# Five engine programs written straight behind a kernel's opening instead of inside a block

## What was changed

The `Block` is no longer made. The five functions keep their bodies, become ordinary functions, and are called one after another at the end of the kernel, each with its engine, so that each engine's instructions follow directly on the opening, with no branch into them and no meeting behind them.

```diff
--- before.py
+++ after.py
@@ -196,10 +196,7 @@
             g, rest = divmod(p - (GROUP - 1) - LAG - steps, GROUP)
             return g if rest == 0 and 0 <= g < GROUPS else None
 
-        block = stack.enter_context(nc.Block())
-
-        @block.sync
-        def _(sp):
+        def sync_program(sp):
             sp.dma_start(x_row[:, :], x).then_inc(x_in, 16)
             for s in range(CTX_SLOTS):
                 sp.dma_start(stage[:, s, :].bitcast(F32), ctx_in[:, s, :]).then_inc(ctx_arrived[s], 16)
@@ -222,8 +219,7 @@
             sp.dma_start(out_turned, outT[:, :]).then_inc(out_done, 16)
             sp.wait_ge(out_done, 16 * len(DOWN_BLOCKS))
 
-        @block.gpsimd
-        def _(pool):
+        def gpsimd_program(pool):
             nc.gpsimd.memset(ident[:, :], 0.0).then_inc(pool_step, 1)
             pool.wait_ge(pool_step, 1)
             nc.gpsimd.affine_select(out=ident[:, :], in_=ident[:, :], compare_op=ALU.not_equal, fill=1.0,
@@ -242,8 +238,7 @@
                 pool.wait_ge(block_scaled, b + 1)
                 nc.gpsimd.tensor_tensor(x1[:, cols], scaled[:, 0:width], x1[:, cols], ALU.add).then_inc(out_ready, 1)
 
-        @block.tensor
-        def _(pe):
+        def tensor_program(pe):
             pe.wait_ge(ident_ready, 1)
             pe.wait_ge(a_ready, 1)
             for k in range(KT):
@@ -318,8 +313,7 @@
                                        start=(f == 0 and part == 0), stop=(f == FT - 1 and part == 1))
                 mm.then_inc(piece_used, 1)
 
-        @block.scalar
-        def _(act):
+        def scalar_program(act):
             def affine(dst, src, scale, bias):
                 return nc.scalar.activation(dst, src, ACT.Identity, scale=scale, bias=bias)
 
@@ -400,8 +394,7 @@
                     act.wait_ge(h_ready, g + 1)
                     nc.scalar.copy(hid[:, g * GROUP:(g + 1) * GROUP, 0, :], hfull[:, :, :]).then_inc(hid_hi, 1)
 
-        @block.vector
-        def _(dve):
+        def vector_program(dve):
             V = nc.vector
             chain = [0]
 
@@ -616,6 +609,12 @@
                         scale_block(b)
             finish_turned()
 
+        sync_program(nc.sync)
+        gpsimd_program(nc.gpsimd)
+        tensor_program(nc.tensor)
+        scalar_program(nc.scalar)
+        vector_program(nc.vector)
+
 
 def kernel(**inputs):
     import numpy as np
```

## The computation

```python
def fake_quant(x, scale, zp):
    q = jnp.clip(jnp.round(x / scale + zp), 0.0, 255.0)
    return (q - zp) * scale

def xattn(x1, x2):                       # (2, 512, 1024) @ (2, 1024, 1024)
    return fake_quant(x1, x1_scale, x1_zp) @ fake_quant(x2, x2_scale, x2_zp)

def ffn(x):                              # gate_t, up_t: (3584, 1024), down_t: (1024, 3584), int32 in -1..1
    gate_out = x @ (gate_t * gate_s[:, None]).T
    up_out = x @ (up_t * up_s[:, None]).T
    return (silu(gate_out) * up_out) @ (down_t * down_s[:, None]).T

x = x + tanh(g_xattn) * xattn(layernorm(x), ctx_4096)
x = x + tanh(g_ffn) * ffn(layernorm(x))
```

## The kernel as it stood

| | us |
|---|---|
| median of 3 runs (157.15 to 157.8) | 157.32 |
| the profiled execution, its own time | 157.33 |
| its span, first to last instruction, slowest core | 155.2 |
| spans of the 8 cores | 152.8 to 155.2 |

### Profiler output for the unedited kernel

One profiled execution on the slowest core, in us unless ns is written; L12 is line 12 of the kernel. 1 busy time (PEld: TensorE's weight loads), 2 busy tenths in 40 slices (PEclk: granted clock), 3 DMA queues, 4 the chain that ended last, 5 costly groups with the idle time before them and its releaser, 6 DMA issues.

```text
span 155.2 us, 2013 instructions; the slowest of 8 cores (152.8 to 155.2 us)
## 1 busy us (share of the span) xinstructions
PE 93.8 (60%) x673; PEld 61.9 (40%) x673; DVE 89.3 (58%) x207; ACT 79.8 (51%) x117; POOL 5.0 (3%) x12
## 2 busy tenths in 40 slices
PE   0000599117999996565576457644757466757863
PEld 0000334005888885453464346433422122323342
DVE  0287899888999955537456375364644411432342
ACT  3039998228188855436455465355534432433441
POOL 2000030000000000000000000000000000020020
PEclk9999999855899999999999999999999999999999
DMA  3999999999999999999999999999999999999991
GB/s 111 244 296 331 311 344 346 344 329 348 334 344 338 329 340 331 346 329 346 338 340 342 319 336 348 336 315 321 342 346 338 348 341 326 344 322 318 312 332 35
DMA packets 8651, 49.44 MB, mean 318 GB/s; under 512 B 961, under 2 KB 1601, under 8 KB 3650
## 3 DMA queue, kind: packets, MB, share of 16 engines
q1 hardware_dynamic: 8642, 49.32, 94.8%
HBM read 48.80 MB, written 0.52 MB: 318 GB/s over the span
## 4 chain that ended last, share of the span: by engine, by line
DMA 72%; PE 12%; ACT 8%; DVE 4%; issue 2%; SPq 0%; DVEq 0%; ACTq 0%
DMA stage<-in_down 36%; DMA stage<-in_gate_up 30%; PE ps L261 6%; DMA stage<-in_ctx 6%; ACT w L341 3%; PE ps L290 3%; ACT stage L324 2%; PE ps L271 1%; PE ps L315 1%; DVE x_row L572 1%; DVE stats L424 1%; ACT a_q L356 1%; ACT xq L351 1%; ACT aT L361 1%; PE ps L250 1%
## 5 line engine op out<-in xcount | busy, mean ns | idle before, releaser
L341 ACT CAST w<-stage 128x1024 f16<-128x1024 int32 (+5 forms) x52 | 45.5, 880 | 47.3 <-DMA stage<-in_down 24.0
L290 PE MATMUL ps<-xT,w 128*128 128x256 f16 x448 | 53.1, 277 | 20.8 <-ACT w L341 20.0
L470 DVE CAST w<-stage 128x1024 f16<-128x1024 int32 (+5 forms) x52 | 30.7, 591 | 52.1 <-DMA stage<-in_down 27.0
L290 PEld LDWEIGHTS ps<-xT,w 128*128 128x128 f16 x448 | 43.1, 99 | 30.9 <-ACT w L341 13.8
L315 PE MATMUL ps<-w,hid 128*128 128x512 f16 (+1 forms) x112 | 23.8, 354 | 12.8 <-DVE w L470 11.6
L315 PEld LDWEIGHTS ps<-w,hid 128*128 128x128 f16 x112 | 9.7, 98 | 26.9 <-DVE w L470 18.1
L396 ACT ACTIVATE silu<-gate,gs_eff 128x128 f32<-128x128 f32 x28 | 9.7, 393 | 6.4 <-DVE gate L483 6.3
L324 ACT ACTIVATE stage<-stage,x_row,der 128x1024 f32<-128x1024 f32 x8 | 9.5, 1230 | 3.2 <-DMA stage<-in_ctx 3.2
L250 PE MATMUL ps<-ident,a_q 128*128 128x128 f16 x8 | 1.0, 308 | 16.1 <-ACT a_q L356 16.1
L261 PE MATMUL ps<-w,aT 128*128 128x512 f16 x32 | 9.4, 468 | 1.2 <-ACT aT L361 1.2
L483 DVE TENSOR_REDUCE up<-ps 128x256 f32<-128x512 f32 x14 | 9.6, 684 | 0.6 <-PE ps L290 0.4
(11 more groups left out here) (69 smaller groups left out, 41.9 us busy)
## 6 DMA issues: line engine op xcount, KB each, us to landing
stage<-in_gate_up SPq DMA_DIRECT2D x28, 1024.0 KB, 23.6
stage<-in_down SPq DMA_DIRECT2D x7, 1024.0 KB, 27.6
stage<-in_ctx SPq DMA_DIRECT2D x4, 1024.0 KB, 13.2
stage<-in_down SPq DMA_DIRECT2D x5, 768.0 KB, 24.7
stage<-in_down SPq DMA_DIRECT2D x4, 384.0 KB, 18.3
stage<-in_down SPq DMA_DIRECT2D x5, 256.0 KB, 8.0
x_row<-in_x SPq DMA_DIRECT2D x1, 543.5 KB, 6.0
stage<-in_down SPq DMA_DIRECT2D x2, 192.0 KB, 10.2
```

The source lines that it names most:

```text
L290: mm = pe.matmul(ps[:, bank + a, j * 2 * P:(j + 1) * 2 * P], weights[:, a, k, :], xT[:, k, :, :].rearrange("p m c -> p (m c)"), start=(k = ...
L341: nc.scalar.copy(w16[:, p % RING, mine], stage[:, (p + CTX_SLOTS) % STAGE, mine]).then_inc(act_cast, 1)
L470: V.tensor_copy(w16[:, p % RING, mine], stage[:, (p + CTX_SLOTS) % STAGE, mine]).then_inc(dve_cast, 1)
```

## Measured

The kernel now needs 0.69% less time.

| | before | after |
|---|---|---|
| median of 6 runs, us | 157.37 (157.15 to 157.8) | 156.40 (156.02 to 156.5) |
| ratio to before, 95% interval | | 0.9931 (0.991 to 0.9951) |
| profiled execution, its own time, us | 157.33 | 156.33 |
| its span, us | 155.2 | 155.0 |
| time less span, us | 2.1 | 1.3 |

The kernel became 0.97 us, or 0.7%, faster; the interval of the ratio makes that 0.77 to 1.42 us. Some executions of a kernel have one die of the chip slower than the other, and all comparisons here leave them out. Most of the gain does not lie in the span: in the profiled execution 0.2 us are gone from the span and 0.8 us from what lies outside it.

A forecast was written before the change was run, and what follows sets the result against it. The weight stream was taken to set the end between the kernel's two ends; entry 0.05 us plus exit 0.3 us made 0.35 us, so 157.3 - 0.35 = 157.0 us, with a range of 156.2 to 157.5 us.

The forecast's parts named there:

- The stream bounds the kernel: Between the kernel's two ends: the weight stream sets the end, 72% of the chain of waits being DMA, issued by SyncE.
- the entry: Kernel start, behind the opening: removing the branch into the programs gives at most 0.05 us before the first transfer at 0.73 us.
- The exit inside the span: Kernel end, from the last landing at 154.9 us to the span's end at 155.2 us: 0.3 us can go.
- What lies outside the span: The profiled execution's 2.1 us outside the span: if half went, 156.0 us; such a gain was given a quarter.
- The reason offered for such a gain: Outside the span: branches out of five separate programs may cost time there that no row shows.
- The way to slower: Instructions loaded at other moments stall SyncE's issue or a cast by about 1 us, giving 158.0 us; slower given 0.06.

## Afterwards

### Why the kernel became faster by 0.7%, and where the prediction was right and wrong

**The main cause.** Leaving the block made all five engines wait for each other until the last result had landed, and only then could GpSimd begin what it has to do behind its program. With GpSimd alone held to the landing, with no meeting and no branch, the time outside the span was 1.83 us; with nobody held it was 1.3 us; with all four engines held it was 1.87 us. The held GpSimd's wait ends at 160.1 us of its trace, as SyncE's does, so it is not a late waking. So GpSimd's closing takes about 0.5 us longer than SyncE's. (The 1.8 and 1.3 us also hold whatever lies ahead of the first instruction, which no run separates.) Without the meeting GpSimd is done early. The timeline of the kernel before, and then that of the kernel after, show its last instruction:

```profile
148.56 0.99 POOL L243 TENSOR_TENSOR x_row<-scaled,x_row 128x384 f32<-128x384 f32 x1 [11.60 <-DVE scaled L513]
```

```profile
149.26 0.99 POOL L239 TENSOR_TENSOR x_row<-scaled,x_row 128x384 f32<-128x384 f32 x1 [11.08 <-DVE scaled L506]
```

In the kernel after it ends at 150.25 us, 4.8 us ahead of the end of the span at 155.0 us, so its closing passes under the last products and the last transfer. TensorE and VectorE end at 153.05 and 153.42 us in that execution and close in time too (1.55 us outside the span with TensorE held, 1.50 us with ScalarE and VectorE held). What is left behind the landing is SyncE's alone.

**The sum, by runs.** Measured were 157.37 - 156.40 = 0.97 us. The parts are best counted from the landing of the last result to the end of the execution, since the change moves the end of the span as well. The traces give the time from the landing to the end of the span, the same on all cores of a kernel within 0.01 us:

| | landing to the span's end, us | outside the span, us | together |
|---|---|---|---|
| the kernel before | 0.40 | 2.02 | 2.42 |
| the meeting alone put back | 0.29 | 1.99 | 2.28 |
| four engines held, no meeting | 0.08 | 1.87 | 1.95 |
| GpSimd held, no meeting | 0.04 | 1.83 | 1.87 |
| the branches alone put back | 0.05 | 1.41 | 1.46 |
| the kernel after | 0.03 | 1.31 | 1.34 |

- 0.53 us are the holding of GpSimd (1.87 - 1.34), and 0.08 us that of the other engines beside it (1.95 - 1.87).
- 0.33 us are what the meeting adds to mere holding (2.28 - 1.95): 0.21 us in the span, its drains and semaphores, and 0.12 us outside. The cause of the 0.12 us is open. Only with the meeting is 8 KB of instructions loaded behind the span, but on the slowest core of both profiled executions that transfer ended 2.35 us behind the span where the time outside it was 2.1 us, so the end did not wait for the whole packet, if the measured time covers the whole span.
- 0.14 us is the branch out of the programs (2.42 - 2.28), 0.11 us of it in the span; with no meeting it was 0.12 us (1.46 - 1.34). The kernel with the meeting alone took 157.22 us, 0.14% under the kernel before and not told apart from it.

That makes 1.08 us, where 0.97 us was measured with an interval of 0.77 to 1.42 us; between chips the numbers outside the span differ by up to 0.06 us. The meeting accounts for nearly all of it: with both branches put back and no meeting the kernel took 156.11 us, a ratio of 0.9933 (0.9909 to 0.9958), against 0.9931 for the change as a whole.

**The stream bounds the kernel, and the entry gives next to nothing: right.** The prediction allowed 0.05 us for the branch in. The first transfer starts at 0.73 us before, after, and with the branch put back; the entry gave nothing that can be measured, and no row shows a branch there. The chain stayed at 72% DMA.

**The exit inside the span gives 0.3 us: right in size.** The prediction took the time between the landing and the end of the span, 155.2 - 154.9 us. The traces have 0.40 us from the landing to the span's end before and 0.03 us after: the wait of 0.2 us for the others and its neighbours disappeared, and the span now ends with the landing.

**What lies outside the span: the step that failed.** The prediction's sum stopped at the end of the span, which gave 157.0 us, and it set the 2.1 us outside aside as something that no row shows, with a chance of one in four for a gain there. The time came out at 156.4 us: inside the range of 156.2 to 157.5 us, but on the faster side of half a per cent, to which it gave 0.24. The sum had 0.35 of the 0.97 us, so that the number lies inside the range is in part luck. The missing term is 0.7 to 0.8 us (2.02 - 1.29 us on one chip, 2.1 - 1.3 us in the profiled executions). Rows did bear on it: GpSimd's last instruction ended 5.7 us ahead of the end of the span of the kernel before (148.56 + 0.99 = 149.55 us, the row above), and the meeting kept it, and the three other engines, from going on. Work that each engine has behind its own program was thus put behind the landing. The missing step was to ask, of a meeting at the end, not what it takes but what it delays.

**The reason offered for such a gain: wrong.** The prediction thought of the branches out of five separate programs. They cost 0.1 us. The page "Runtime: NRT & Kernel Launch" of the Trainium skill, in its section on instruction fetch mechanics, says that a taken branch whose target isn't in the loaded window forces a load of code before the engine goes on. These runs show no such stall: neither branch came with an instruction packet behind the span, and the packet came with the meeting, without a branch. Whether a target lay outside the window no row tells.

The same page's section on the preamble and postamble breakdown lists, behind a kernel, a wait for all engines, a reset of semaphores on each engine and a reset of the DMA rings, of some 1.5, 1.5 and 2 us. It may be what each engine does behind its program; no record of these traces shows such instructions. The page's times do not fit the time measured here: all that lay outside the span of the kernel after was 1.3 us.

**The way to slower, a stall of about 1 us as code is loaded at other moments: did not come.** Five packets on one instruction queue and four on the other lie within the span before and after, and the transfers still start at 0.73 and 1.16 us (1.17 before).

### What to carry to other kernels

A meeting of all engines at the end of a kernel can cost more than its wait shows (here 0.94 us, 2.28 - 1.34, against 0.2 us), because it moves every engine's closing work behind the last transfer; let only the engine that must wait for the last transfer do so, and let GpSimd, whose closing was the longest here (0.5 us longer than SyncE's), end its program as early as it can. When a change touches the start or the end of a program, compare the execution's own time less its span, and not only the span: 0.8 us of this gain lay there, in a number that was steady while the spans scattered. Branches into and out of straight programs are hardly worth removing for their own sake: here they made 0.1 us together, all of it by the branch out.

### What the runs showed that was not expected

- What an engine does behind its program counts in the time when it is held to the last landing: outside the span lay 1.3 us with SyncE alone waiting, 1.50 us with ScalarE and VectorE held, 1.55 us with TensorE held (two executions), and 1.83 us with GpSimd held. The parts do not add up (all four: 1.87 us).
- With the meeting an 8 KB instruction packet is loaded about 1.8 us behind the span, and in no other kernel looked at here. It stood out as the only record behind the span, and it misled: holding the engines cost 0.56 us without it.
- A drain at the end of each program cost at most 0.06 us (1.37 against 1.31 us outside the span, on different chips, which themselves differ by as much).
